# A gated cross-attention block with experts: expert chunks of 512 tokens, combine weights spread by DMA, and the routing of batches 0 to 3 placed inside attention

## The chip, the cores and the metric

The kernel runs on one core of one Trainium2 chip. The time is the device time of one execution in microseconds, the median of several runs. A core has TensorE (PE; its weight loads are shown apart as PEld), VectorE (DVE), ScalarE (ACT), GpSimd (POOL) and SyncE (SP), which here only issues DMAs. Each engine runs its own list in order, and they meet at semaphores. All code here is written by hand for each engine, with its waits.

## What is computed

Eight batches of 256 tokens, 128 wide. First attention with 16 heads of width 8 over a context, with a linear bias that also masks; then a gate and 16 experts of width 64, of which each token uses two, beside one shared expert of width 128.

```python
# attention, q from the normalised x, k = v = ctx
scores = einsum('bhtd,bhsd->bhts', qh, kh) / sqrt(dh) + bias      # bias: -inf where s > t
x = x + tanh(g_xattn) * einsum('bhts,bhsd->bhtd', softmax(scores), vh)
# experts
xf = layernorm(x)
p = softmax(xf @ gate_w.T); s = p + gate_b
keep = the 2 of 4 groups of 4 experts with the largest sum of their two best s
idx = top 2 of s within keep;  combine = one_hot(idx) * p[idx]
h = silu(xf @ We1 + be1) * (xf @ We3 + be3)
y = sum over experts of combine * (h @ We2 + be2)
z = silu(xf @ ws1 + bs1) * (xf @ ws3 + bs3) @ ws2 + bs2
out = x + tanh(g_ffn) * (y + z)
```

## The kernel before

**Attention.** A batch is four units of four heads (`UPB` = 4), and a unit's scores are made in two halves. TensorE computes scores into bank_s only to find their maxima (`scores`, L1107 to L1120), VectorE reduces them (`maximum`, L593), POOL puts the maxima into the rows of qcat (`shift`), TensorE transposes those again (`second`, L1130), VectorE copies them to q2T (`second_q`, L586), and TensorE computes the transposed scores with the maxima taken off into bank_st (`scores_t`). ScalarE takes the exponential (`exponent`, L966), TensorE multiplies by the values (`values`, L1157 and L1161), and the outputs are transposed (`outputs`, L1172), normalised on VectorE (onorm, L816) and added to xs on POOL (`residual`, L444). The functions `body` on each engine spell out the order of one batch, unit by unit, with older units (one to four back) mixed in; `batches` calls it for b = 0 to 8, where b = 8 is the drain.

**Routing.** In batch 7 and in the drain, VectorE takes the statistics of the new x (`tile_stats_2`, `merge_stats_2`, `variance_2`), POOL raises them to the power -1/2 and normalises (L470, L477, L480), TensorE transposes the tokens (`tokens_t`, L1191) in groups (`ROUTED`), ScalarE copies the high part (`high`, xTh) and VectorE the rest (`low`, xTl). The logits are made expert by token (`logits`, L1201 to L1203), copied by ScalarE (`log_out`) and transposed back (`by_token`). `keep_warm` is filler for TensorE. Softmax is in shares; `choose` picks two experts per token in 7 pieces per batch, on VectorE.

**Experts.** A batch of 256 tokens is nine chunks (`CH`: eight of two experts each and the shared one). For each chunk TensorE's `hidden` makes six products in fp32r: high weights by high and low tokens, low weights by high tokens, for We1 and for We3 (L1316 to L1318). `spread` (L1327) multiplies the combine weights cT by a 0/1 matrix, so that each expert's weight stands on its 64 partitions. ScalarE takes Silu (L1056) and copies the spread weights (L1070), VectorE forms u (L929), POOL multiplies u by the spread weights to hid (L522), and TensorE's `down` adds w2 times hid in fp32 (L1338; two records per product) to ps_y, with one bias product be2r per batch. There are three slots (`SLOTS`) of each buffer. `choose` of the next batch runs between the u of a batch. At the end of a batch ScalarE moves y (L1063), TensorE transposes it (L1366), VectorE adds it to xs (L915), and SP sends 128 KB out (L366).

## Time and profile before

| | before |
|---|---|
| median of three runs | 262.94 us (261.96 to 263.34) |
| the profiled execution | 263.3 us, its span 261.4 us |
| TensorE busy | 238.7 us, 91% of the span |
| VectorE busy | 209.6 us, 80% |
| ScalarE busy | 162.2 us, 62% |
| POOL busy | 130.0 us, 50% |
| DMA | 6.34 MB, almost all in the first 20 us |

The busy shares are means over stages with different limits. Matmuls are pipelined and their ends are modelled, so their starts say more than their durations. The page also has the granted clock of TensorE in 40 slices: full, except for two slices a little beyond the middle, where it is at half.

### The profile page before, as it was taken

What the parts mean: (1) busy time and instruction counts of PE and PEld (TensorE: products, weight loads), DVE (VectorE), ACT (ScalarE), POOL (GpSimd) and SP (SyncE); (2) the same over time, 40 slices, a digit from 0 to 9 for tenths busy, and PEclk for the clock granted to TensorE, in tenths of its full rate; (3) what the DMA queues carried; (4) which work ended last, traced back from release to release, by engine and by line L of the source; (5) the groups of instructions that cost most, each with busy time, mean ns of one, the idle gap of its engine ahead of it and who ended that gap; (6) DMA issues with size and microseconds to landing.
All of it is one profiled execution on the core that took longest, in us unless ns stands there. A gap on an engine that the chain in (4) does not pass through costs nothing.

```text
span 261.4 us, 8238 instructions
## 1 busy us (share of the span) xinstructions
PE 238.7 (91%) x2770; PEld 175.9 (67%) x2770; DVE 209.6 (80%) x621; ACT 162.2 (62%) x311; POOL 130.0 (50%) x231
## 2 busy tenths in 40 slices
PE   8768999999999999998866999999999999999993
PEld 2435666666666666665533468898989898989892
DVE  6888999888998989889664399797969797979541
ACT  3226878998888888888742164555555555564651
POOL 2765255566756566317763105353535353535451
PEclk9999999999999999999995599999999999999998
DMA  7990000000000000000000000000000000000000
GB/s 213 293 238 1 3 3 8 4 3 0 6 3 3 0 3 4 3 4 4 3 3 0 0 1 0 4 20 4 20 0 20 0 20 0 20 0 20 3 21 20
DMA packets 12571, 6.34 MB, mean 24 GB/s; under 512 B 4521, under 2 KB 12284, under 8 KB 12540
## 3 DMA queue, kind: packets, MB, share of 16 engines
q1 hardware_dynamic: 12246, 5.48, 8.1%
q8 instruction: 20, 0.33, 0.5%
q10 hardware_dynamic: 294, 0.44, 0.5%
q14 instruction: 11, 0.09, 0.1%
HBM read 4.87 MB, written 1.05 MB: 23 GB/s over the span
## 4 chain that ended last, share of the span: by engine, by line
PE 40%; DVE 37%; issue 12%; ACT 3%; POOL 3%; DVEq 2%; DMA 1%; POOLq 0%; ACTq 0%
DVE negmax L593 9%; PE bank_av L1157 5%; PE bank_av L1338 4%; PE bank_s L1091 3%; PE bank_t L1104 3%; DVE u L929 3%; PE bank_t L1130 3%; PE bank_st L1091 2%; DVE choice L754 2%; PE bank_av L1161 2%; PE bank_ot L1172 2%; PE bank_t L1316 2%; DVE choice L766 2%; PE bank_st L1142 2%; PE bank_t L1318 1%
## 5 line engine op out<-in xcount | busy, mean ns | idle before, releaser
L522 POOL TENSOR_TENSOR hid<-u,spreadc 128x256 f32<-128x256 f32 x64 | 46.9, 738 | 63.9 <-DVE u L929 43.7
L593 DVE TENSOR_REDUCE negmax<-bank_s 128x6 f32<-128x768 f32 x64 | 60.7, 949 | 6.3 <-PE bank_s L1120 5.0
L966 ACT ACTIVATE prob<-bank_st 128x768 f32<-128x768 f32 x64 | 52.2, 816 | 13.8 <-PE bank_st L1146 13.7
L1338 PE MATMUL bank_av<-hid,w 128*128 128x256 f32 x144 | 45.1, 396 | 0.8 <-POOL hid L522 0.2
L1056 ACT ACTIVATE s<-bank_t,bcol 128x256 f32<-128x256 f32 x48 | 22.8, 475 | 31.9 <-PE bank_t L1318 31.9
L960 ACT COPY qkT<-bank_t 128x1024 bf16<-128x1024 bf16 x32 | 32.2, 1008 | 6.0 <-PE bank_t L1104 6.0
L929 DVE SCALAR_TENSOR_TENSOR u<-bank_t,bcol,s 128x256 f32<-128x256 f32 x48 | 23.1, 481 | 14.5 <-ACT s L1056 14.2
L1316 PE MATMUL bank_t<-xTh,w13h 128*128 (+1 forms) x96 | 34.3, 357 | 0.4 <-ACT spreadc L1070 0.2
L1318 PE MATMUL bank_t<-xTh,w13l 128*128 (+1 forms) x96 | 27.1, 282 | 0.0
L1317 PE MATMUL bank_t<-xTl,w13h 128*128 (+1 forms) x96 | 26.9, 280 | 0.0
L1091 PE MATMUL bank_s<-maskb 64*128 64x128 bf16 x256 | 18.4, 219 | 7.4 <-DVE negmax L593 6.0
L1338 PEld LDWEIGHTS bank_av<-hid,w 128*128 128x128 f32 x144 | 21.8, 189 | 4.2 <-POOL hid L522 3.0
L1091 PEld LDWEIGHTS bank_s<-maskb 64*128 64x128 bf16 x256 | 8.4, 94 | 21.4 <-issue 19.9
L425 POOL TENSOR_SCALAR qcat<-negmax 128x8 bf16<-128x8 f32 x28 | 6.5, 232 | 32.0 <-DVE negmax L600 31.8
L1157 PE MATMUL bank_av<-prob,vcat 128*32 128x256 f32 x256 | 20.9, 399 | 0.0
L1217 PE MATMUL bank_av<-warm 128*128 128x512 bf16 x55 | 19.1, 485 | 1.2 <-DVE warm L530 1.2
L1316 PEld LDWEIGHTS bank_t<-xTh,w13h 128*128 128x128 f32 x96 | 18.2, 189 | 2.5 <-issue 0.9
L1091 PE MATMUL bank_st<-maskb 64*128 64x128 bf16 x256 | 18.3, 218 | 1.4 <-ACT prob L966 1.4
L1317 PEld LDWEIGHTS bank_t<-xTl,w13h 128*128 128x128 f32 x96 | 18.1, 189 | 0.9
L1318 PEld LDWEIGHTS bank_t<-xTh,w13l 128*128 128x128 f32 x96 | 18.1, 189 | 0.0
L1142 PE MATMUL bank_st<-q2T,qkT 53*128 53x256 bf16 x128 | 18.0, 271 | 0.0
L1120 PE MATMUL bank_s<-qkT 51*128 51x256 bf16 x128 | 17.9, 267 | 0.0
(161 smaller groups left out, 620.0 us busy)
## 6 DMA issues: line engine op xcount, KB each, us to landing
w<-We_in SPq DMA_DIRECT2D x3, 512.0 KB, 5.0
y_out<-outb SPq DMA_DIRECT2D x8, 128.0 KB, 1.8
xs<-x_in SPq DMA_DIRECT2D x1, 896.0 KB, 6.6
cs<-ctx_in SPq DMA_DIRECT2D x1, 896.0 KB, 9.2
spreadf<-spread_in SPq DMA_DIRECT2D x1, 512.0 KB
maskf<-masks_in ACTq DMA_DIRECT2D x1, 320.0 KB, 4.2
w<-ws_in SPq DMA_DIRECT2D x3, 64.0 KB, 3.8
xs<-x_in SPq DMA_DIRECT2D x1, 128.0 KB, 3.0
```

Source lines behind the costliest of these rows:

```text
L522: g.tensor_tensor(hid[:, slot, :], u[:, slot, :], spreadc[:, slot, :], ALU.mult).then_inc(hid_done, 1)
L593: v.tensor_reduce(negmax[:, j % 2, 2 * a:2 * a + 2, :], bank_s[:, :, 0:3 * P].rearrange("p h (n s) -> p h n s", s=P), AX_X, ALU.max, negat ...
L929: v.scalar_tensor_tensor(target[:, k % SLOTS, :], ps_h[k % SLOTS][:, SEQ:2 * SEQ], bcol[:, CH + k:CH + k + 1], s1[:, k % SLOTS, :], ALU.ad ...
L960: s.copy(qkT[:, j, :, :], ps_t).then_inc(qk_ready, 1)
L966: s.activation(prob[:, j % 2, 2 * a:2 * a + 2, :], bank_st[:, :, 0:3 * P], ACT.Exp).then_inc(exp_done, 1)
L1091: mm(blocks, spread[rows, :], edge[rows, :].unsqueeze(1).to_broadcast([ROWS, 2, ROWS]), start=part == 0, stop=False, skip_group_check=True)
L1142: mm(bank_st[:, p, 0:SEQ], qkT[rows, j, a, SEQ:SEQ + P], q2T[rows, j % 2, a, :], start=False, stop=True, skip_group_check=True)
L1157: mm(bank_av[h * QUAD:(h + 1) * QUAD, 0, 0:SEQ], vcat[:, odd, 0, HPU * j + h, :], prob[:, j % 2, h, 0:SEQ], start=True, stop=False, skip_g ...
L1316: mm(target, w13h[:, m, k, :], xTh[:, tokens], start=True, stop=False, skip_group_check=True)
L1317: mm(target, w13h[:, m, k, :], xTl[:, tokens], start=False, stop=False, skip_group_check=True)
L1318: last = mm(target, w13l[:, m, k, :], xTh[:, tokens], start=False, stop=True, skip_group_check=True)
L1338: last = mm(ps_y, w2[:, k, :], hid[:, k % SLOTS, :], start=k == 0, stop=k == RCH, skip_group_check=True)
```

## The change

- The expert stage works on four groups of 512 tokens (`TG`), 36 chunks in all, unrolled. u has 13 buffers, hid 4, and the PSUM pairs for h1 and h3 are two slots of two banks. In groups 0 to 2 the shared expert comes first (`expert_of`), and its u goes straight into `down`. The table `DOWNS` says how many `down` have been issued by step t: one until t = 12, then about two per step until they trail `hidden` by two (`LAG`).
- The spread products, their matrix (512 KB of input) and ScalarE's copies go. Instead ScalarE writes the transposed weights of a group to cx, SP stores them in DRAM (`combine_scratch`) and reads them back with a source repeated over 64 partitions, two DMAs for each pair of chunks, into six buffers cb.
- The statistics, power, normalising (now on ScalarE), transposes and hi/lo split of batches 0 to 5, and the logits of batches 0 to 3, are placed in attention, one batch at a time (batch b - 2 or b - 3 in the `body` of b). Logits are made token by expert, six small products per batch, so there is no transposing back. The token transposes and logits use the upper half of bank_t2, whose lower half `second` writes and `second_q` reads; the waits say that nobody reads while TensorE writes there.
- `choose` runs twice for eight tiles each, in eight pieces: in the last units of attention and the first hidden, and at t = 14 to 17. The drain is written out: units of attention with `hidden(0)` to `hidden(3)` between them. `keep_warm` goes there.
- Small weights are transposed in batch 0, and the low parts of the weights are made in batches 1 to 6.

```diff
-SLOTS = 3
+SLOTS = 2
+U_BUFS = 13
+H_BUFS = 4
+CB_BUFS = 6
+LAG = 2
+DRAIN = 4
+WEIGHTS_AT = (6, 8, 20, 27)
+OUT_AT = (17, 22, 30)
+DOWNS = (0,) * 4 + (1,) * 9 + (2, 4, 5, 7, 9, 11, 13, 15, 17, 19, 21)
...
+            def send_weights(g):
+                sp.wait_ge(ct_ready, 2 * g + 2)
+                sp.dma_start(scratch[g], cx[:, g % 2, :]).then_inc(cx_sent, 16)
+                sp.wait_ge(cx_sent, 16 * (g + 1))
+                rows = scratch[g].rearrange("(c e) t -> e c t", e=EPC)
+                for part in range(RCH // CB_STEP):
+                    n = RCH // CB_STEP * g + part
+                    wait(sp, hid_done, CB_STEP * (n - CB_BUFS + 1))
+                    for e in range(EPC):
+                        source = rows[e, part * CB_STEP:(part + 1) * CB_STEP, :].unsqueeze(0)
+                        sp.dma_start(cb[e * INTER:(e + 1) * INTER, n % CB_BUFS, :, :],
+                                     source.to_broadcast([INTER, CB_STEP, TG])).then_inc(cb_in[n % CB_BUFS], 16)
...
             def second_q(b, j):
                 n = UPB * b + j
                 dve.wait_ge(t2_done, n + 1)
+                if j == 0:
+                    wait(dve, xt_done, b - 2)
+                if j == 1:
+                    wait(dve, logit_done, min(b - 2, EARLY_LOGITS))
...
+                    if b == B - 1 and j == 0:
+                        softmax_end(0)
+                    if b == B - 1 and j == 2:
+                        choose(0, 0)
...
+                    if 1 <= b < 7 and j == 3:
+                        low_weights(b - 1)
+                    if 2 <= b < 2 + EARLY:
+                        if j == 0:
+                            tile_stats_2(b - 2)
+                        if j == 1:
+                            merge_stats_2(b - 2)
+                            variance_2(b - 2)
+                        if j == 3:
+                            shift_2(b - 2)
+                    if 3 <= b and j == 1:
+                        low(b - 3)
+                    if b == B - 2 and j == 3:
+                        softmax_start(0)
...
+            second_q(B - 1, 3)
+            choose(0, 1)
+            choose(0, 2)
+            gated(0)
+            low(EARLY - 1)
+            choose(0, 3)
+            unit_pair_out(B - 1, 1)
+            gated(1)
+            choose(0, 4)
+            choose(0, 5)
+            gated(2)
+            choose(0, 6)
+            choose(0, 7)
+            gated(3)
+            unit_pair_out(B - 1, 3)
...
+            exponent(B - 1, 2, 0)
+            normalised(EARLY - 1)
+            gate(0)
+            exponent(B - 1, 2, 1)
+            outputs(B - 1, 1)
+            exponent(B - 1, 3, 0)
+            high(EARLY - 1)
+            gate(1)
+            exponent(B - 1, 3, 1)
+            outputs(B - 1, 2)
+            gate(2)
+            outputs(B - 1, 3)
+            gate(3)
...
+                    if 3 <= b and j == 1:
+                        tokens_t(b - 3)
+                    if 3 <= b < 3 + EARLY_LOGITS and j == 2:
+                        early_logits(b - 3)
...
+            def hidden(c):
+                g, k, slot = c // CH, expert_of(c), c % SLOTS
+                tokens = slice(TG * g, TG * (g + 1))
+                wait(pe, u_done, c - SLOTS + 1)
...
+                for m, done in enumerate((h1_done, h3_done)):
+                    target = ps_h[slot][m]
+                    mm(target, w13h[:, m, k, :], xTh[:, tokens], start=True, stop=False)
+                    mm(target, w13h[:, m, k, :], xTl[:, tokens], start=False, stop=False)
+                    mm(target, w13l[:, m, k, :], xTh[:, tokens], start=False, stop=True).then_inc(done, 1)
...
+            for t in range(DRAIN, CHUNKS + LAG):
+                if t < CHUNKS:
+                    hidden(t)
+                if t == 9:
+                    tokens_t(EARLY)
+                if t == 12:
+                    last_logits()
+                if t in WEIGHTS_AT:
+                    weights_t(WEIGHTS_AT.index(t))
+                for d in range(downs_through(t - 1), downs_through(t)):
+                    down(d)
+                if t in OUT_AT:
+                    y_transposed(OUT_AT.index(t))
+            y_transposed(NG - 1)
```

## Rows read from the trace of the kernel before

**Rows 1.** Windows: length, busy us and count per engine, granted clock, DMA share, GB/s.

```profile
13.40:125.55 112.15, 103.90 (x1867) 68.36 (x1868) 100.64 (x235) 89.08 (x130) 65.41 (x135) 1.00 0.06 16
125.55:151.75 26.20, 21.42 (x171) 11.01 (x170) 14.18 (x65) 10.52 (x23) 10.97 (x19) 0.74 0.01 1
151.75:255.20 103.45, 100.31 (x680) 90.97 (x679) 83.46 (x291) 57.89 (x152) 46.23 (x63) 1.00 0.03 10
```

**Rows 2.** Windows of batches 5 and 6, from first maximum to first maximum.

```profile
84.64:98.74 14.10, 13.71 (x252) 9.00 (x248) 12.96 (x31) 11.56 (x17) 9.32 (x20) 1.00 0.01 2
98.74:112.27 13.53, 13.25 (x250) 9.02 (x248) 11.48 (x23) 11.56 (x17) 6.88 (x17) 1.00 0.02 4
```

**Rows 3.** Timeline in the transition: start, us, engine, line, instruction, idle before it.

```profile
135.33 0.20 PEld L1191 LDWEIGHTS bank_t<-cst,xh 128*128 128x128 f32 x2 [1.90 <-POOL xh L480]
```

**Rows 4.** Timeline of TensorE late in the expert stage.

```profile
252.80 0.59 PE L1338 MATMUL bank_av<-hid,w 128*128 128x256 f32 x2
...
253.94 0.28 PE L1327 MATMUL bank_st<-cT,spreadr 128*128 128x256 f32 x1
254.06 0.59 PE L1338 MATMUL bank_av<-hid,w 128*128 128x256 f32 x2
```

**Rows 5.** Timeline of TensorE: two logit products of 512 columns in a row.

```profile
130.13 0.39 PE L1201 MATMUL bank_s<-xTh,gwT 128*16 128x512 f32 x1
130.35 0.40 PE L1202 MATMUL bank_s<-xTh,gwT 128*16 128x512 f32 x1
```

**Rows 6.** Groups by line and shape: count, busy us, mean ns, idle before.

```profile
L966 ACT ACTIVATE prob<-bank_st 128x768 f32<-128x768 f32 x64 | 52.2, 816 | 13.8 <-PE bank_st L1146 13.7
L929 DVE SCALAR_TENSOR_TENSOR u<-bank_t,bcol,s 128x256 f32<-128x256 f32 x48 | 23.1, 481 | 14.5 <-ACT s L1056 14.2
L1056 ACT ACTIVATE s<-bank_t,bcol 128x256 f32<-128x256 f32 x48 | 22.8, 475 | 31.9 <-PE bank_t L1318 31.9
L1070 ACT COPY spreadc<-bank_st 128x256 f32<-128x256 f32 x40 | 14.6, 365 | 0.0
L613 DVE BATCH_NORM_STATS2 stats<-xs 128x6 f32<-128x128 f32 x16 | 3.7, 279 | 0.6 <-POOL xs L444 0.6
L783 DVE TENSOR_TENSOR w13l<-w,w13h 128x384 fp32r<-128x384 f32 x6 | 3.3, 549 | 0.0
L647 DVE TENSOR_TENSOR xTl<-bank_t,xTh 128x512 fp32r<-128x512 f32 x3 | 2.1, 685 | 2.6 <-ACT xTh L986 2.6
L986 ACT CAST xTh<-bank_t 128x512 fp32r<-128x512 f32 x3 | 1.8, 591 | 2.6 <-PE bank_t L1191 2.6
L647 DVE TENSOR_TENSOR xTl<-bank_t,xTh 128x256 fp32r<-128x256 f32 x2 | 0.8, 425 | 4.4 <-ACT xTh L986 4.4
```

**Rows 7.** The same view for POOL.

```profile
L522 POOL TENSOR_TENSOR hid<-u,spreadc 128x256 f32<-128x256 f32 x64 | 46.9, 738 | 63.9 <-DVE u L929 43.7 <-ACT spreadc L1070 12.8 <-PE bank_av L1338 6.3
L444 POOL TENSOR_TENSOR xs<-onorm,xs 128x128 f32<-128x128 f32 x16 | 7.3, 456 | 13.7 <-DVE onorm L816 13.7
```

**Rows 8.** Timeline of ScalarE where the first Silu comes.

```profile
152.56 1.28 ACT L1056 ACT_TABLE_LOAD   x1
153.85 0.47 ACT L1056 ACTIVATE s<-bank_t,bcol 128x256 f32<-128x256 f32 x1
```

**Rows 9.** Timeline of VectorE's choose beside POOL.

```profile
157.54 0.73 POOL L522 TENSOR_TENSOR hid<-u,spreadc 128x256 f32<-128x256 f32 x1 [0.50 <-DVE u L929]
157.57 0.75 DVE L714 TENSOR_TENSOR rank<-narrow 128x32 f32<-128x32 f32 x1
...
158.46 0.19 DVE L718 TENSOR_TENSOR rank<-equal,cst 128x32 f32<-128x32 f32 x1
```

**Rows 10.** A DMA issue of the page (KB each, us to landing), and an early window.

```profile
y_out<-outb SPq DMA_DIRECT2D x8, 128.0 KB, 1.8
...
6.50:13.00 6.50, 5.08 (x40) 2.62 (x39) 5.81 (x15) 1.40 (x4) 4.71 (x8) 1.00 1.14 293
```

**Rows 11.** Timeline at the end of the span.

```profile
257.24 0.47 ACT L1063 ACTIVATE yT<-bank_av,bcol 128x256 f32<-128x256 f32 x1 [1.36 <-PE bank_av L1338]
```

More of the change, by code:

```diff
@@ L310, in back @@
             return b + (j - steps) // per, (j - steps) % per
-        def routed(group):
-            first, last = ROUTED[group]
-            return slice(SEQ * first, SEQ * last), slice(0, SEQ * (last - first))
         def exists(b):
@@ L652, in _, with part_tiles @@
             shift, total, inv = (one[:, n, :] for n in range(3))
-            def softmax_start(part, past):
-                first, last = SHARES[part]
-                n, m = slice(TPB * first, TPB * last), TPB * (last - first)
-                dve.wait_ge(logit_done, [group for group, to in enumerate(ROUTED) if to[0] < last][-1] + 1)
-                v.tensor_reduce(shift[:, n], ps_logit[:, n, :], AX_X, ALU.max, negate=True).then_inc(soft_step, 1)
+            def part_tiles(part):
+                return slice(*PARTS[part])
@@ L679, in add_bias @@
+                v.tensor_tensor(biased[:, n, :], p_val[:, n, :], gateb[:, :].unsqueeze(1).to_broadcast(all_e(part)),
                                 ALU.add).then_inc(soft_done, 1)
[L682 to L686 removed]
@@ L752, in choose @@
+                    v.scalar_tensor_tensor(limited, hot, MASKED, limited, ALU.mult, ALU.add).then_inc(choose_step, 1)
+                if piece == 5:
                     dve.wait_ge(choose_step, past + 14)
-                    for n in range(TPB):
-                        last = v.scalar_tensor_tensor(numbered[:, n:n + 1, :], limited[:, n:n + 1, :],
-                                                      best[:, n:n + 1], numbers, ALU.is_equal, ALU.mult)
-                    last.then_inc(choose_step, 1)
+                    v.tensor_reduce(most, limited, AX_X, ALU.max).then_inc(choose_step, 1)
@@ L941, in _ @@
+            finish(NG - 1)
         @block.scalar
@@ L1074, in _, with gate @@
-            repeated(act, experts)
+                    if b == 4 and j == 1:
+                        act.wait_ge(be2_in, 16 * 3)
+                        s.copy(be2r[:, :], be2f[:, :]).then_inc(be2_hi, 1)
+                    if b == B - 2 and j == 3:
+                        softmax_exp(0)
+            batches(act, body)
+            def gate(c):
+                k, slot = expert_of(c), c % SLOTS
+                act.wait_ge(h1_done, c + 1)
+                wait(act, u_done, c - SLOTS + 1)
+                s.activation(s1[:, slot, :], ps_h[slot][0], ACT.Silu, bias=bcol[:, k:k + 1]).then_inc(silu_done, 1)
@@ L1213, in by_token, with last_logits @@
+            def last_logits():
+                pe.wait_ge(xtl_ready, len(STAT_GROUPS))
+                for n in range(*PARTS[1]):
+                    last = logits(n, ps_logit_last[:, n - PARTS[1][0], :])
                 last.then_inc(logit_done, 1)
@@ new lines, in y_transposed @@
+            def y_transposed(g):
+                pe.wait_ge(y_out, g + 1)
+                wait(pe, out_ready, g)
+                pe.wait_ge(ct_ready, 2 * NG if g == NG - 1 else 2 * sum(at <= OUT_AT[g] for at in WEIGHTS_AT))
+                for n in range(GT):
+                    last = transpose(ps_yt[:, n * P:(n + 1) * P], yT[:, n * P:(n + 1) * P], ident)
+                last.then_inc(yt_done, 1)
+            scores_t(B - 1, 2, 0)
+            outputs(B - 1, 0)
+            hidden(0)
+            scores_t(B - 1, 2, 1)
```

769 lines of the change are left out of this document (355 added, 414 removed).

## The prediction

> **What bounds the kernel now.** I read the stage windows first. They cut the span at the last row maximum of attention, the first expert product and the last one: 125.55 us of start and attention, 26.20 of transition, 103.45 of experts, and the 6.20 that are left are the tail [rows 1]. The profiled run took 263.3 us for its span of 261.4, so 1.9 us lie outside; the median of the runs is 0.4 below it, and I carry both offsets to the end. Then each stage for itself. In attention TensorE and VectorE take turns on bank_s: a maximum of 0.95 us, then the scores for the next. A batch with 12.96 us of VectorE work takes 14.10, one with 11.48 takes 13.53 [rows 2]; so up to about 92% busy VectorE work is cheap (1.48 us cost 0.57), and beyond that it should cost its whole length and more. The transition is a chain through all engines: residual, statistics, power, normalise on POOL, transposes, logits, and so on. Its mean granted clock is 0.74 [rows 1], so TensorE spends much of it on the lower of its two levels (1.2 against 2.4 GHz), after waits for POOL such as one of 1.90 us [rows 3]. In the expert stage TensorE never rests: one chunk of 256 tokens every 1.26 us, with 0.12 us from one one-pass product to the next [rows 4]; 72 of these make 90.9 of the 103.45 us, the rest are transposes, bias products and small waits.
>
> **The change, part by part.** (1) *Chunks of 512 tokens.* Six products of one pass each at 512 columns follow one another 0.22 us apart [rows 5], so hidden() costs 1.32 us where two halves took 12 x 0.118 = 1.42. The fp32 product down() takes what is left of 1.263 us after seven one-pass products of 0.118: 0.44 at 256 columns, by doubling 0.865 at 512. The spread product falls away (2 x 0.118 per 512 tokens). A chunk costs 2.19 us of TensorE against 2.53, and 36 chunks save 12.3. ScalarE loses the copy of the spread weights (0.365 us each). VectorE's u grows from 0.48 to 0.75, for xTl takes 0.26 more for 256 more columns; Silu grows from 0.475 to 0.69, as ScalarE's copies do between 256 (0.365) and 512 columns (0.591) [rows 6]. POOL's hid grows from 0.74 to about 1.28 at the slope between its 128 and 256 columns, 0.456 and 0.738 [rows 7]; below 2.19, so off the path.
>
> (2) *Routing inside attention.* Per batch from b = 2 VectorE gets two statistics (0.28 each), two merges, variance and shift (short ones, 0.16 to 0.19 as the shortest in [rows 9]), and from b = 3 low (0.425) [rows 6]: 1.64 us. The low weights (0.55 a piece) go from two pieces in each of batches 3 to 5 to one in each of batches 1 to 6. Softmax of part 0 and choose piece 0 fall into batches 6 and 7, and batch 7 loses the four sets of statistics that it had. Net VectorE work: batch 1 -0.4, batch 2 +1.8, batches 3 to 5 +1.1 each, batch 6 +2.6, batch 7 -0.6. At 92% busy this gives about 15.3 us for batches 3 to 5 (14.1 of work, +1.2 each), 15.3 for batch 6 (+1.8), +1.0 for batch 2 and -0.2 for batch 1, in all +6.2. Two waits are new, because ps_xt and ps_logit share bank_t2 with q2T's source: second_q of j = 0 waits for the token transposes, and low behind it waits for ScalarE's copy (0.37), while the next maximum queues behind both; second_q of j = 1 waits for six logit products (six weight loads at about 0.12 us, 0.7). What lies in the shadow of the 0.95 us maximum is hidden. I take 0.6 and 0.5 us left over, five and four times: +5.0. Part of that is in the 8% already, so I book +10 for attention, between +5 (waits hidden) and +15 (TensorE's 1.0 us per batch on top). The last maximum then ends at 135.6. Residual and power on POOL and the normalising on ScalarE (0.6 per batch, ScalarE is 82% busy in [rows 2]) have room. The weight DMAs have landed before they are wanted a batch earlier.
>
> (3) *The transition* is replaced by the last units of attention with hidden(0) to hidden(3) between them. ScalarE is what ends last here. Its order alternates Exp and Silu, and a change of function costs a table load of 1.28 us [rows 8]: Silu, Exp, Silu, Exp, Silu make five. Four exponentials at 0.82 [rows 6], four Silu at 0.69, four copies at 0.37 of the kind of spreadc, two normalisings of 0.3 and 6.4 of loads are 14.5 us; TensorE has only some 11.4 there (6.2 of attention work and four hidden). VectorE adds choose pieces 1 to 7 for eight tiles, with low(5) waiting for ScalarE in front of them, and gated(3) comes after piece 7. I get hidden(5), which needs gated(3), 16.8 us after the last maximum: 152.4, with five chunks already done. The one load here begins at 152.56 and Silu at 153.85, so 1.28 us is all that it costs ScalarE; that a switch costs more where it also waits for what runs before it is part of rival (b).
> The Trainium skill (ScalarE: Activation LUTs, What ACT_TABLE_LOAD costs) gives about 2.66 us for every switch, a load and a drain. By that the five would cost 6.9 us more; the trace does not agree, for its 1.28 us hold all of the time between the two activations.
>
> (4) *From hidden(5) to the last down.* 31 x 1.32 + 36 x 0.865 + four bias products (0.9) + 32 transposes (3.8) + 24 small logit products (2.8) + four token transposes (0.5) = 80.0 us. On top, stalls. With two PSUM slots, hidden(c) waits for gated(c-2); that chain (0.66 + 0.17 + 0.69 + 0.75 and semaphores) is 2.4 of 2.64 us, so statistics, low and normalising of the last batches stick out by 2.4 us. The two table loads at t = 12, for softmax and back, lie beside the small logit products. Then choose for part 1 runs while POOL is busy with hid: a VectorE operation with two SBUF inputs that is 0.19 us alone took 0.75 when it started beside hid, and ended with it [rows 9]. Hid of 1.28 us, twice per step of 3.05 us, makes each of the four steps at t = 14 to 17 about 4.4 us for VectorE; over them and softmax I book 5.0 us, between 1 and 9. Last, the weights of group 3: weights_t(3) is at t = 27 and down(27) wants them at t = 29, 4.4 us of TensorE work later. The path is a copy (0.59), a DMA to DRAM (1.8 as y_out's), two broadcasts of 256 KB, and hid: y_out's 128 KB land in 1.8, and 384 KB more at the start's 293 GB/s are 1.3 [rows 10]; I take 2.9 for the broadcasts, 0.8 for issue and hand-over and 1.3 for hid, so 7.4 and a stall of 3.0, between 0 and 6. Groups 0 to 2 have 9 us or more. Stalls 10.4; the last down ends at 152.4 + 80.0 + 10.4 = 242.8.
>
> (5) *The tail.* From the start of the last yT activation to the end of the span are 4.2 us [rows 11]. At 512 columns the activation, two more transposes and the result add 0.7, the pipeline's end 0.2: 5.1. Span 247.9, run 249.8, median **249.5**.
>
> **Rivals.** *(a) The stalls are hidden*: attention grows by 5, the choose phase and group 3 cost 2 together. These two were booked at 8 of the 10.4, so 249.5 - 5 - 6 = 238.5. For it: before, the stage lost only 103.45 - 90.9 us to choose, bias products and transposes together. Against it: hid is now nearly twice as long and POOL catches up without a rest. *(b) More sticks*: attention +15, and each of the five table switches costs almost 0.8 us on top of its 1.28, since the engine has to run empty ahead of it: 249.5 + 5 + 4 = 258.5. For it: a fixed order on all engines, in which nothing can go ahead of a late piece; against it: the one switch that the trace has. By the figure of ScalarE: Activation LUTs in the Trainium skill this rival would come out at 261. *(c) The spread is bound by the transfers, slower than before*: 16 pairs of broadcasts write 8.4 MB. The start of the kernel moved 293 GB/s at best [rows 10]; at that a pair takes 1.8 us, against 4.4 us of TensorE work. It decides from about 6.0 us a pair on (85 GB/s), for then 16 pairs from about 160 us on end where the kernel ended before. If 64 reads of the same DRAM row slow it to 75 GB/s, 16 x 7.0 = 112 us give some 275. No row shows such reads. *(d) Attention alone eats it*: if every batch from 2 on pays VectorE, TensorE and both waits in series, some 4 us more in each of six batches, 273; the batch of 14.10 us with both engines over 90% busy shows that they overlap, which speaks against it. *(e)* The change does nothing: excluded, since 64 spread products and 64 copies of ScalarE go.
>
> **How the numbers follow.** Forecast 0.45, (a) 0.27, (b) 0.18, (c) 0.05, (d) 0.05. A measurement here can tell 0.5% (1.3 us) from no change. The range runs from 237 (a little under (a)) to 261 (above (b)); outside are (c), (d) and the ends of (a). Faster by over 0.5%: 0.87, within it 0.03 (the upper end of (b)), slower 0.10.
>
> **What would show it.** Right: batches 3 to 6 take 15 to 16 us from maximum to maximum; eight table loads in the whole run, five of them within 16 us of the last maximum; pitch of hidden and one down 2.19 us from t = 31 on; a gap of some 3 us before the first down of group 3; two-input VectorE operations near 1 us beside hid of 1.28. TensorE's clock stays at its upper level from attention to the end. Wrong: the attention batches stay at 14 (the waits were free), or a pair of broadcasts over 4.4 us, with POOL waiting for DMA all along, or hid over 2.2 us, which would make POOL the bound.

## The result, and the profile after

The changed kernel takes **250.7 us** (median of four runs, 250.65 to 252.18) against 262.86 for the one before: a ratio of 0.956, with a 95% interval of 0.954 to 0.959. It is 4.4% faster, and the forecast was 249.5. Every time given is the median of the fast runs; a run over 1.5% above the fastest of its kernel counts as slow, and of all runs only one does. The profiled execution has a span of 248.8 us where 247.9 were forecast. That agreement hides larger errors with opposite signs, so I read the stages one by one.

The windows of the changed kernel, cut at the last row maximum, at hidden(5) and at the end of the last down, then batches 4 and 6 (length, busy us and count for PE, PEld, DVE, ACT and POOL, granted clock, DMA share, GB/s):

```profile
14.80:130.77 115.97, 107.20 (x1899) 72.31 (x1902) 104.50 (x265) 93.73 (x150) 63.69 (x132) 1.00 0.03 8
130.77:150.99 20.22, 16.55 (x138) 10.43 (x131) 11.14 (x36) 15.64 (x22) 1.37 (x4) 0.83 0.00 1
150.99:243.85 92.86, 86.49 (x318) 56.81 (x316) 43.11 (x81) 32.21 (x50) 42.38 (x34) 0.94 0.44 101
...
71.76:86.73 14.97, 14.26 (x259) 9.92 (x258) 13.60 (x37) 12.91 (x22) 9.73 (x21) 1.00 0.01 2
...
101.68:117.16 15.48, 14.78 (x267) 10.45 (x266) 13.43 (x34) 12.71 (x21) 7.74 (x18) 1.00 0.01 3
```

| stretch | forecast | measured | difference |
|---|---|---|---|
| start to the end of the last maximum | 135.6 | 130.77 | -4.8 |
| from there to hidden(5) | 16.8 | 20.22 | +3.4 |
| hidden(5) to the end of the last down | 90.4 | 92.86 | +2.5 |
| tail | 5.1 | 4.95 | -0.15 |

Where the time came from: for that I take a mark that both kernels have, the last activation, because the cut at 255.20 in [rows 1] lies ahead of the last downs.

```profile
244.04 0.69 ACT L1107 ACTIVATE w<-bank_st,bcol 128x512 f32<-128x512 f32 x1 [2.59 <-PE bank_st L1385]
```

From the last maximum to that mark it was 131.7 us (125.55 to 257.24, [rows 1] and [rows 11]); now it is 113.3 (130.77 to 244.04), which is 18.4 us less. Attention ends 5.2 us later than it did, since it now carries the routing: batches 4 and 6 are the rows that answer to [rows 2], 14.97 and 15.48 us where two batches took 14.10 and 13.53. From the mark to the end of the span it is 4.76 us, 0.6 more than before. Together, -18.4 + 5.2 + 0.6, the span is 12.6 us shorter.

Groups and DMA issues of the page after (the last number of a group is the idle time before it, and what ended it):

```profile
L543 POOL TENSOR_TENSOR hid<-u,cb 128x512 f32<-128x512 f32 x32 | 40.9, 1293 | 43.7 <-DVE u L937 18.4
L1011 ACT ACTIVATE prob<-bank_st 128x768 f32<-128x768 f32 x64 | 52.1, 815 | 10.9 <-PE bank_st L1209 10.3
...
L937 DVE SCALAR_TENSOR_TENSOR u<-bank_t,bcol,s 128x512 f32<-128x512 f32 x18 | 13.5, 749 | 27.2 <-ACT s L1095 25.6
L1095 ACT ACTIVATE s<-bank_s,bcol 128x512 f32<-128x512 f32 x18 | 12.4, 688 | 28.3 <-PE bank_s L1364 28.3
...
cb<-combine_scratch SPq DMA_DIRECT2D x32, 256.0 KB, 5.7
...
y_out<-w SPq DMA_DIRECT2D x4, 256.0 KB, 2.8
```

The estimated durations of the new instructions hold: hid 1.293 (1.28 forecast), u 0.749 (0.75), Silu 0.688 (0.69). The exponential is what it was [rows 6]. What none of the estimates had is the 5.7 us from issue to landing of a broadcast.

TensorE's timeline, at three places: the transition, the start of group 3, and two late chunks.

```profile
137.70 0.29 PE L1152 MATMUL bank_st<-maskb 64*128 64x128 bf16 x4 [2.38 <-ACT prob L1011]
...
139.88 0.76 PE L1362 MATMUL bank_t<-xTh,w13h 128*128 128x512 f32 x1 [1.09 <-DVE xTl L672]
140.44 0.63 PE L1363 MATMUL bank_t<-xTl,w13h 128*128 128x512 f32 x1
140.87 0.63 PE L1364 MATMUL bank_t<-xTh,w13l 128*128 128x512 f32 x1
...
219.29 0.40 PE L1364 MATMUL bank_t<-xTh,w13l 128*128 128x512 f32 x1
224.11 2.04 PE L1385 MATMUL bank_st<-hid,w 128*128 128x512 f32 x2 [4.42 <-POOL hid L543]
225.16 1.42 PE L1362 MATMUL bank_s<-xTh,w13h 128*128 128x512 f32 x1
226.38 0.63 PE L1363 MATMUL bank_s<-xTl,w13h 128*128 128x512 f32 x1
...
232.71 0.79 PE L1362 MATMUL bank_s<-xTh,w13h 128*128 128x512 f32 x1
...
234.96 0.80 PE L1362 MATMUL bank_t<-xTh,w13h 128*128 128x512 f32 x1
```

Three things are to be seen. First, TensorE stands twice in the transition (2.38 us for an exponential, 1.09 us for the low part of the tokens) and once, for 4.42 us, ahead of group 3. Secondly, behind the second stop of the transition and behind the one ahead of group 3 the products follow one another 0.43 us apart instead of 0.23: that is the lower of the two clock levels (1.2 GHz), and the page has it as dips in its 40 slices.

```profile
PEclk9999999999999999999999589997999999995998
```

The first dip (slices 23 and 24) is the transition, the next (slice 28) the chunks behind the last logits, and the third the start of group 3. Thirdly, the steady pitch is 2.25 us (232.71 to 234.96), 0.06 above the forecast.

### The profile page after: what moved, and what is told of

The parts are those of the page before. It is cut to its first block, busy times and chain, and to the rows that moved or that the text cites. A ratio compares the mean times of both kernels' runs of the same rounds, so it can differ in the third digit from the quotient of the medians.

```text
span 248.8 us, 6409 instructions
## 1 busy us (share of the span) xinstructions
PE 221.1 (89%) x2411; PEld 144.5 (58%) x2413; DVE 171.3 (69%) x416; ACT 146.5 (59%) x228; POOL 115.4 (46%) x185
## 4 chain that ended last, share of the span: by engine, by line
PE 58%; DVE 23%; issue 8%; ACT 6%; DMA 1%; POOL 1%; DVEq 0%; ACTq 0%; POOLq 0%
DVE negmax L619 11%; PE bank_st L1385 7%; PE bank_av L1385 6%; PE bank_av L1220 4%; PE bank_t L1362 4%; PE bank_s L1152 3%; PE bank_t L1165 3%; PE bank_t L1364 3%; PE bank_t L1363 3%; PE bank_s L1362 3%; PE bank_s L1364 3%; PE bank_s L1363 3%; PE bank_t L1193 2%; PE bank_st L1152 2%; DVE q2T L612 2%
## 5 line engine op out<-in xcount | busy, mean ns | idle before, releaser
L543 POOL TENSOR_TENSOR hid<-u,cb 128x512 f32<-128x512 f32 x32 | 40.9, 1293 | 43.7 <-DVE u L937 18.4
L937 DVE SCALAR_TENSOR_TENSOR u<-bank_t,bcol,s 128x512 f32<-128x512 f32 x18 | 13.5, 749 | 27.2 <-ACT s L1095 25.6
L1095 ACT ACTIVATE s<-bank_s,bcol 128x512 f32<-128x512 f32 x18 | 12.4, 688 | 28.3 <-PE bank_s L1364 28.3
L937 DVE SCALAR_TENSOR_TENSOR u<-bank_s,bcol,s 128x512 f32<-128x512 f32 x18 | 13.4, 747 | 21.9 <-ACT s L1095 12.9
L1095 ACT ACTIVATE s<-bank_t,bcol 128x512 f32<-128x512 f32 x18 | 12.4, 686 | 24.9 <-PE bank_t L1364 24.9
L1152 PE MATMUL bank_s<-maskb 64*128 64x128 bf16 x256 | 18.4, 219 | 9.5 <-DVE negmax L619 7.2
L1385 PE MATMUL bank_st<-hid,w 128*128 128x512 f32 x32 | 17.3, 646 | 4.4 <-POOL hid L543 4.4
L1362 PE MATMUL bank_t<-xTh,w13h 128*128 128x512 f32 x36 | 19.7, 549 | 1.4 <-DVE xTl L672 1.1
L1362 PE MATMUL bank_s<-xTh,w13h 128*128 128x512 f32 x36 | 19.7, 546 | 0.0
L1165 PE MATMUL bank_t<-identb,qcat 128*128 128x128 bf16 x128 | 16.3, 222 | 2.0 <-DVE qcat L599 2.0
L1385 PE MATMUL bank_av<-hid,w 128*128 128x512 f32 x32 | 16.2, 615 | 0.0
```

Source lines behind the costliest of these rows:

```text
L543: g.tensor_tensor(hid[:, r % H_BUFS, :], u[:, c % U_BUFS, :], cb[:, part % CB_BUFS, r % CB_STEP, :], ALU.mult).then_inc(hid_done, 1)
L937: v.scalar_tensor_tensor(u[:, c % U_BUFS, :], ps_h[slot][1], bcol[:, CH + k:CH + k + 1], s1[:, slot, :], ALU.add, ALU.mult).then_inc(u_don ...
L1095: s.activation(s1[:, slot, :], ps_h[slot][0], ACT.Silu, bias=bcol[:, k:k + 1]).then_inc(silu_done, 1)
L1152: mm(blocks, spread[rows, :], edge[rows, :].unsqueeze(1).to_broadcast([ROWS, 2, ROWS]), start=part == 0, stop=False, skip_group_check=True)
L1165: last = transpose(ps_t[:, a, at:at + P], cat[:, odd, t, HPU * j + 2 * a:HPU * j + 2 * a + 2, :] .rearrange("p h r -> p (h r)"), identb[:, :])
L1362: mm(target, w13h[:, m, k, :], xTh[:, tokens], start=True, stop=False)
```

## The experiments

They are in order of what they test. "h5" is the distance from the start of the last row maximum to hidden(5), 21.18 us in the changed kernel (20.22 from the end of that maximum). Four kernels leave something of the computation out or change it; it is said where they stand. Batch 0 took between 14.87 and 16.27 us from one run to another in stretches that no edit but one touched, so a difference of 1 us between two kernels means little unless the stages show it.

### The start of group 3

**Weights three chunks earlier.**

```diff
-WEIGHTS_AT = (6, 8, 20, 27)
+WEIGHTS_AT = (6, 8, 20, 24)
```

> The weights of group 3 are transposed at step t = 24 instead of 27; nothing else changes. Theory: in the changed kernel TensorE waits 4.42 us for the first hid of group 3, and then works some 5 us at the lower clock, 3.0 us lost; with three steps (6.7 us) of lead both vanish, 250.7 - 7 = 243.7 us (243 to 245), the granted clock stays up from 175 us on, and POOL's wait for cb falls from 14.0 to under 7 us. Prediction's step: a stall of 3.0 us, so 247.7. Rival: the transfers only collide with those of group 2 and the wait shows up elsewhere, 249 to 251.

Measured: **243.82 us**, ratio 0.928 (0.922 to 0.933), that is 6.9 less than the changed kernel. TensorE's timeline at the same place:

```profile
220.78 1.02 PE L1385 MATMUL bank_st<-hid,w 128*128 128x512 f32 x2
221.24 0.79 PE L1362 MATMUL bank_s<-xTh,w13h 128*128 128x512 f32 x1
```

No idle stands before the first down of the group, and the chunks behind it run at the upper clock. From hidden(29) to hidden(31) it is 5.49 us (218.98 to 224.47) where the changed kernel has 13.05 (217.72 to 230.77). So the one late start costs 4.42 us of waiting **and** about 3.0 us at the lower clock: hidden(30) to hidden(31) takes 5.61 against 3.23, and the first down to hidden(30) 1.05 against 0.46. The wait was in my sum, with 3.0 us, and the clock behind it was not.

**One pair of broadcasts at a time.** SyncE's and POOL's timeline of the changed kernel show the path of group 3's weights:

```profile
216.29 0.31 SPq L388 DMA_DIRECT2D combine_scratch<-prob  x1
217.86 5.14 SPq L396 DMA_DIRECT2D cb<-combine_scratch  x8
...
222.70 3.71 POOL L543 TENSOR_TENSOR hid<-u,cb 128x512 f32<-128x512 f32 x3 [7.95 <-DMA cb<-combine_scratch]
```

The write to DRAM takes 1.57 us, the eight broadcasts take 5.14 us to issue (0.64 each), and POOL starts 4.84 us after the first. Is it the bandwidth, shared by eight, that makes the first ones late? In the next kernel SyncE goes on only after the first routed product of the group. (The expectation speaks of four broadcasts that this product needs. A pair of chunks is two of them, 512 KB: two are in flight here, not four. No row shows its 331 GB/s.)

```diff
                 for part in range(RCH // CB_STEP):
                     n = RCH // CB_STEP * g + part
+                    if g == NG - 1 and part == 1:
+                        sp.wait_ge(hid_done, RCH * g + 1)
```

> As the changed kernel, but SyncE issues group 3's second and later pairs of broadcasts only after the first routed product of that group, so that four of them (1 MB) are in flight instead of eight when TensorE waits. The changed kernel's first product of group 3 starts 4.84 us after the first broadcast is issued (217.86 to 222.70). Theory, the eight share the bandwidth and delay the first four: that time falls to 3.5 to 4.2 us (1 MB at the 331 GB/s of the busiest stretch is 3.2 us). Rival, issuing four at 0.64 us each and the landing of the last one (2.8 us, as a block of the output takes) set it: 4.6 to 4.9 us as before. The whole kernel is no faster by either, 250.5 to 253, since the second pair now starts later.

Measured: 252.7 us in one run. SyncE's and POOL's timeline, and the view of DMA issues in the stretch of the first ones:

```profile
219.79 10.24 SPq L398 DMA_DIRECT2D cb<-combine_scratch  x8
...
224.92 2.48 POOL L545 TENSOR_TENSOR hid<-u,cb 128x512 f32<-128x512 f32 x2 [8.23 <-DMA cb<-combine_scratch]
```

```profile
cb<-combine_scratch SPq DMA_DIRECT2D x2, 256.0 KB, 4.2
```

From the first issue to the product it is 5.13 us, no less than the 4.84 with eight in flight, so the theory of the shared bandwidth falls. The rival said 4.6 to 4.9 and is nearer, but its working (four issues and a landing of 2.8) is wrong too: it is one more issue, 0.64 us, and a landing of 4.2. The changed kernel says the same of its own eight, in the view of cb from 214 to 232 us:

```profile
DMA to landing us min/median/max: 3.6/5.5/7.0
```

The first of them lands 3.6 us after its issue and the last 7.0, though they are issued 0.64 us apart: what is issued behind a broadcast does not delay it, and what is ahead of it seems to. From 221.4 to 229.4 (the last is issued at 222.4) one lands each 1.15 us, which is about 230 GB/s. A broadcast of 256 KB with little beside it takes 4.2 us to land, where y_out's 256 KB take 2.8 in the other direction. Why it takes longer (the source row is read again for each of 64 partitions) was not tested.

### The transition

**Exp in place of the first four Silu.** The values of these four chunks are therefore not those of the reference; everything else is done.

```diff
-                s.activation(s1[:, slot, :], ps_h[slot][0], ACT.Silu, bias=bcol[:, k:k + 1]).then_inc(silu_done, 1)
+                s.activation(s1[:, slot, :], ps_h[slot][0], ACT.Exp if c < DRAIN else ACT.Silu, bias=bcol[:, k:k + 1]).then_inc(silu_done, 1)
```

> Leaves out Silu for the first four chunks: their activation is Exp, on the same tiles, so that those chunks hold wrong values and four of the eight table loads go (5.1 us of ScalarE). Theory: ScalarE's alternation sets the end of the transition; the fifth hidden starts 5 to 7 us earlier, the clock stays up there, 244 to 246 us. Rival 1: VectorE's choose and the token chain end at the same time, so that 2 us or less come back, 248.5 to 250. Rival 2, the figure of ScalarE: Activation LUTs in the Trainium skill (2.66 us for a switch): four switches are 10.6 us, down to 240.

Measured: **247.21 us**, ratio 0.943 (0.938 to 0.948). Four table loads are gone (5.1 us of ScalarE), h5 falls from 21.18 to 17.36, and the granted clock stays at 1.00 where it was 0.84 and 0.60. So the loads hold up 3.8 us of the chain, part of it by way of the clock. That is less than the 5 to 7 us expected, and more than the 2 us of the first rival; the 10.6 us of the second do not appear. The windows 134 to 140 and 140 to 146 us, of the changed kernel and then of this one:

```profile
134.00:140.00 6.00, 2.52 (x33) 1.41 (x33) 3.53 (x12) 5.56 (x8) 0.00 (x0) 0.84 0.00 0
140.00:146.00 6.00, 6.00 (x35) 3.63 (x36) 3.66 (x12) 4.41 (x6) 0.46 (x1) 0.60 0.01 3
```

```profile
134.00:140.00 6.00, 3.88 (x44) 2.36 (x44) 4.50 (x15) 2.93 (x5) 0.37 (x1) 1.00 0.01 3
140.00:146.00 6.00, 6.00 (x60) 4.17 (x55) 5.63 (x16) 3.65 (x6) 0.09 (x1) 1.00 0.00 0
```

ScalarE was busy for 5.56 of 6.00 us and TensorE for 2.52; without the loads it is 2.93 and 3.88.

**One table load, by order.** The same can be had with the whole computation, if ScalarE makes all exponents of batch 7 first. TensorE's hidden(2) and hidden(3) and VectorE's gated(0) move behind the pieces of attention in the same way, choose pieces 6 and 7 of part 0 go to t = 4 and 5, and the first weights_t from t = 6 to 7. ScalarE's part:

```diff
-            gate(0)
             exponent(B - 1, 2, 1)
             outputs(B - 1, 1)
             exponent(B - 1, 3, 0)
             high(EARLY - 1)
-            gate(1)
             exponent(B - 1, 3, 1)
             outputs(B - 1, 2)
-            gate(2)
+            gate(0)
+            gate(1)
             outputs(B - 1, 3)
+            gate(2)
             gate(3)
```

> After the last row maximum, ScalarE runs all of its exponents and copies of batch 7 ahead of the first Silu, so the drain holds one table load (1.28 us) instead of five; VectorE normalises and copies ahead of the first gated product, and TensorE's order follows. Theory, the switches are the path (four loads gave back 3.8 us when their Silu was replaced by an exponential): hidden(5) starts 16 to 18 us after the last row maximum instead of 21.2, the gap ahead of group 3's first down stays (2 us of waiting and the lower clock behind it), and the time is 245.5 to 247.5. Rival, VectorE's chain of sums, normalised copies and statistics of batch 7 ends as late as ScalarE does: under 1.5 us is gained, 249 to 250.7. Second rival, the first gated products now come later and hold back the first hidden chunks: the same 249 to 250.7, but with TensorE waiting on VectorE or on u at chunks 4 to 8.

Measured: **250.11 us**, ratio 0.953 (0.950 to 0.955), and h5 is 21.87. The theory missed: nothing is gained beyond the scatter (249.0 to 251.6), though four loads are gone as before. ScalarE's timeline of this kernel:

```profile
140.30 0.81 ACT L1011 ACTIVATE prob<-bank_st 128x768 f32<-128x768 f32 x1 [3.57 <-PE bank_st L1209]
...
142.15 1.28 ACT L1095 ACT_TABLE_LOAD   x1
143.45 0.69 ACT L1095 ACTIVATE s<-bank_s,bcol 128x512 f32<-128x512 f32 x1
```

The last exponential waits 3.57 us for its scores. In TensorE's list these stand behind hidden(1), which waits for the low part of the tokens; and now every Silu stands behind that exponential. The first Silu comes at 143.45 where it came at 134.75, and VectorE waits 5.5 us for it. The time that the loads had taken became waiting on the other engines' lists.

**Two further moves, in the lists of the other two engines.**

```diff
             outputs(B - 1, 1)
-            hidden(1)
             scores_t(B - 1, 3, 1)
             values(B - 1, 2, 1)
+            hidden(1)
             outputs(B - 1, 2)
...
             choose(0, 1)
-            choose(0, 2)
             low(EARLY - 1)
+            choose(0, 2)
             choose(0, 3)
```

> The changed kernel with the drain's order of the 237.99 us version and nothing else of it: one table load, the last scores ahead of the second hidden chunk, low ahead of choosing; group 3's weights still at t = 27. Theory, the loads cost what they hold up, once the order lets the exponents go first: hidden(5) starts 16.3 to 18 us after the last row maximum instead of 21.2, no granted clock under 0.9 before 152 us, and the time is 245.5 to 247.5, with the gap ahead of group 3 as before. Rival, the 238 us came from what was changed with it (logits split, group 3): 249 to 250.7.

Measured: **244.86 us**, ratio 0.935 (0.931 to 0.939), h5 = 16.45. Its ScalarE timeline and the same two windows:

```profile
137.28 0.81 ACT L1011 ACTIVATE prob<-bank_st 128x768 f32<-128x768 f32 x1 [0.37 <-PE bank_st L1209]
...
138.49 1.28 ACT L1095 ACT_TABLE_LOAD   x1
139.79 0.69 ACT L1095 ACTIVATE s<-bank_s,bcol 128x512 f32<-128x512 f32 x1
```

```profile
134.00:140.00 6.00, 5.07 (x66) 2.97 (x63) 3.93 (x14) 4.92 (x8) 0.00 (x0) 1.00 0.00 0
140.00:146.00 6.00, 5.81 (x39) 4.38 (x40) 5.08 (x13) 3.39 (x6) 0.46 (x1) 1.00 0.01 3
```

Two moves are worth 5.3 us over the run before, and with it 5.8 over the changed kernel; what each gives by itself was not tried. The wait for scores is 0.37 us, TensorE is busy for 5.07 us where it was for 2.52, and the clock stays at 1.00 in both windows. Loads, waits and clock are one chain here: with Exp in the place of Silu the loads went and the order stayed, and 3.8 us came back; taken out by an order that puts every Silu behind a late exponential, they brought nothing.

### Choosing beside POOL

**Without pieces 1 to 6 of part 1** (groups 2 and 3 then get no sensible choice of experts; the remaining pieces, transposes and broadcasts run).

```diff
-                if 14 <= t < 18:
-                    choose(1, 2 * t - 28)
-                    choose(1, 2 * t - 27)
+                if t == 14:
+                    choose(1, 0)
+                if t == 17:
+                    choose(1, 7)
```

> Leaves out pieces 1 to 6 of choose for the second half of the tokens, which then take the first half's weights: about 19 VectorE operations with some 8 us go from steps 14 to 17. The prediction booked 5.0 us for their collisions with POOL's hid; if that holds, 245.5 to 247. What the trace of the changed kernel suggests: the two-input operations do wait for hid (1.16 to 1.31 instead of 0.2 to 0.3 us), but in time that VectorE had free; then 249.7 to 250.7, and hidden's pitch at t = 14 to 17 is unchanged within 0.3 us.

Measured: 251.6 us (249.72 to 252.35), ratio 0.955 (0.950 to 0.961). From hidden(13) to hidden(18) it is 17.13 us (169.53 to 186.66), the same as in the changed kernel (168.15 to 185.28). Choosing costs nothing there. (The time lies 0.9 us above the expected range; batch 0 took 15.90 us instead of 14.87.) POOL's and VectorE's timeline of the changed kernel show that the slow-down itself is real:

```profile
174.91 2.63 POOL L543 TENSOR_TENSOR hid<-u,cb 128x512 f32<-128x512 f32 x2 [0.84 <-DVE u L937]
175.19 1.16 DVE L734 TENSOR_TENSOR narrow<-minmax 128x32 f32<-128x32 f32 x1
176.28 1.31 DVE L735 TENSOR_TENSOR narrow<-minmax 128x32 f32<-128x32 f32 x1
...
181.63 1.32 POOL L543 TENSOR_TENSOR hid<-u,cb 128x512 f32<-128x512 f32 x1
181.85 0.29 DVE L765 TENSOR_REDUCE best<-choice 128x8 f32<-128x128 f32 x1
182.17 0.93 DVE L767 TENSOR_TENSOR choice<-choice,best 128x128 f32<-128x128 f32 x1
```

An operation with two inputs that needs 0.19 us alone takes 1.16 and 1.31 and ends with the hid beside it, while a reduction of one input takes its usual 0.29 in the middle of one. The Trainium skill (SBUF — State Buffer, SBUF: two separate sides) says that VectorE's operations with two SBUF inputs and GpSimd's that read SBUF share a pair of ports as an exclusive lock; the trace agrees. But TensorE sets the pitch at these steps with two downs in each, and VectorE has only one u of 0.75 us due in 3.1 to 3.4 us.

### Attention

**Without the logits of batches 0 to 3** (zeros in their place).

```diff
-                    if 3 <= b < 3 + EARLY_LOGITS and j == 2:
-                        early_logits(b - 3)
...
-                    if 3 <= b < 3 + EARLY_LOGITS and j == 2:
-                        logit_copy(b - 3)
...
-                if j == 1:
-                    wait(dve, logit_done, min(b - 2, EARLY_LOGITS))
```

> Leaves out the logits of batches 0 to 3 (24 products, four copies and the waits of second_q on them); softmax of that half runs on zeros. Prediction's step: 0.5 us of wait in each of four batches, so batches 3 to 6 take 14.5 instead of 15.0 and the whole 248.7. Theory from the trace: TensorE is the nearer bound in attention (95% busy by record), so each batch gives back the whole 0.7 us of products: 14.3 a batch, 247.9. Rival: VectorE is the bound there, nothing comes back, 250.2 to 250.9.

**Without the statistics, power and shift of batches 0 to 5** (1 and 0 in their place, so that the tokens are not normalised).

```diff
-                    if 2 <= b < 2 + EARLY:
-                        if j == 0:
-                            tile_stats_2(b - 2)
-                        if j == 1:
-                            merge_stats_2(b - 2)
-                            variance_2(b - 2)
-                        if j == 3:
-                            shift_2(b - 2)
```

> Leaves out the second normalisation's statistics, its power and its shift for batches 0 to 5 (reciprocal deviation 1 and shift 0 in their place). That takes about 1.3 us of VectorE's work from each of batches 2 to 7 and nothing from TensorE. Theory, in batches 3 to 6 of the changed kernel TensorE sets the pitch (its windows show it busy for 14.3 of 15.0 us): under 0.2 us is gained a batch, batches 3 to 6 take 14.7 to 15.0 us each, and the time is 249 to 250.7. Rival, VectorE's row is as full and sets it: 0.6 to 1.3 us a batch, 13.7 to 14.4 us each, and the time is 243 to 247.

Measured: **248.59 us** (0.947, 0.941 to 0.952) without the logits, and **250.59 us** (0.956, 0.953 to 0.959) without the statistics. Batch 4, which takes 14.97 us with TensorE busy for 14.26 and VectorE for 13.60 in the changed kernel, in the first and in the second:

```profile
72.91:87.47 14.56, 13.93 (x253) 9.19 (x252) 13.56 (x36) 12.80 (x21) 9.72 (x21) 1.00 0.01 2
```

```profile
71.65:86.61 14.96, 14.30 (x260) 9.90 (x256) 12.97 (x30) 12.81 (x22) 9.10 (x20) 1.00 0.01 2
```

Six small products less on TensorE (0.33 us of it) shorten the batch by 0.41. Seven operations less on VectorE (0.63 us of it; I had said 1.3) shorten it by 0.01. Batches 3 to 6 lose 0.40 us each on average without the logits; without the statistics, three of them stay as they are and one is 0.28 us longer. So TensorE's work counts there, and VectorE's does not. By the time alone the first kernel does not tell two causes apart: batch 4 is 14.56 us, next to the 14.5 that a wait of 0.5 us would give (the edit takes out the wait of second_q too) and further from the 14.3 of the theory. But in batch 4 of the changed kernel the view of waits lists no wait of VectorE for logits; its only one is 0.6 us for scores. Its 2.1 us in all are not from attention alone: hidden(13) to hidden(14) takes 2.16 us instead of 3.55, h5 is 20.29, and batch 0 is 1.3 us longer.

### Versions that put the gains together

**The first reordered drain with the weights at 24.**

> The reordered drain of the run beside it and group 3's weights started three chunks earlier. Theory, the two costs are separate stretches and add up: its time is that of the run beside it less the 6.9 us which the earlier weights gave alone (250.7 to 243.8), 238.5 to 241. Rival, the costs share something (the clock's lower level appears elsewhere, or the earlier start finds no work to take up): 241.5 to 243.8.

Measured: 242.38 us (241.38 to 243.16; a fourth run, of 245.41, is left out), ratio 0.923 (0.919 to 0.927): 7.7 less than without the earlier weights, which gave 6.9 alone. The range of 238.5 to 241 was missed, since it counted on the gain that the reordered drain did not bring.

**With three small edits on top**: batch 0 waits for the gating weights a little later, the last logits are made in two halves, and the first group's output comes one chunk later.

```diff
-OUT_AT = (17, 22, 30)
+OUT_AT = (18, 22, 30)
...
-                if t == 12:
-                    last_logits()
+                if t in (11, 12):
+                    last_logits(t - 11)
```

> The reordered drain, group 3's weights three chunks earlier, batch 0 waiting for the gating weights at its first output and not at the last head's products, the last batches' 16 tiles of logits in two halves over two chunks, and the first group's output one chunk later. Theory: the first two give 238.5 to 241, and the three small edits at most 1 us each where the trace shows 0.6 to 1.2 us of stall (batch 0, chunk 13 behind the logits, the wait for y of group 0): 236.5 to 240. Rival, the small stalls only move: no faster than the run with the drain and the weights alone, within 0.5 us of it.

Measured: 241.15 us (240.61 to 241.57), ratio 0.919 (0.917 to 0.922). This is 1.2 less, and above the 236.5 to 240 that were expected. Two stretches of the profile are shorter than in the kernel before it, whose profile is of the run of 245.41. One is h5, 18.93 against 21.89, which none of the three edits touches; there the granted clock stayed at 1.00 this time. The other is hidden(11) to hidden(14), 7.67 us against 9.24. It may be the logits in halves, but the kernel of 244.86 us, which has none of the three edits, has 7.66 too. The other two edits bring nothing that can be seen: hidden(17) to hidden(20) is 11.61 against 11.29, and batch 0 takes 15.36, within what it takes without the edit. The same order kept the clock in one kernel and lost it in another; why was not settled.

**The best of all**: this, with the two moves on TensorE and VectorE.

> The kernel with all three edits of the last call (241.15), with TensorE doing the last scores and values of batch 7 ahead of the second hidden chunk, and VectorE the low part of the tokens ahead of choosing. There the last exponent waited 2.9 us for scores that stood behind the second hidden chunk, which waited for the low part; and the first Silu came after it. Theory, that order was what ate the gain of the single table load: the first Silu starts 3 to 4 us earlier, hidden(5) 15 to 17 us after the last row maximum instead of 18.9, and the time is 237.5 to 239.5. Rival, the order was not it (hidden bank release by u, or VectorE's chain, sets the pace): hidden(5) still at 18.5 to 19, 240.6 to 241.6.

Measured: **237.99 us** (237.45 to 238.32), ratio **0.905** (0.900 to 0.909) to the kernel before, 5.1% below the changed kernel. h5 is 16.47. It is 6.9 us below the kernel that has this order of the drain and neither the earlier weights nor the three small edits (244.86), and the earlier weights alone gave 6.9. The two costs lie in separate stretches and add up.

## Why the prediction was right, and where it was not

The time was right to 1.2 us, the sign of the change too, and the stages that gain were named. Point by point:

- **(1) Chunks of 512 tokens: right.** The durations of hid, u and Silu hold within 0.02 us, and the steady pitch is 2.25 where 2.19 was forecast. The difference is hidden(): its products follow one another 0.23 us apart and not 0.22, so it takes 1.40 us instead of 1.32. Over 36 chunks that is some 2 of the 12.3 us that were to be saved. (Doubling the 0.437 us of down at 256 columns gives 0.87, not 0.865, which changes nothing.)
- **(2) Attention: mis-sized, and by a wrong bound.** It was booked at +10 and came out at +5.2, the lower end that was given. The step that failed is "beyond that it should cost its whole length and more", said of VectorE above 92%. It came from two batches in [rows 2] that differ by 1.48 us of VectorE work, but those rows differ on TensorE too, 13.71 against 13.25, in a batch that is over 97% full of TensorE in both. Either column could have explained 0.57 us of pitch, and the runs speak for TensorE: in batch 4, 0.33 us of its work less gave 0.41, and 0.63 of VectorE's gave 0.01. Batch 2 goes past the 92%; here it is before and after:

```profile
42.04:56.05 14.01, 13.06 (x246) 8.92 (x246) 11.86 (x29) 12.49 (x19) 8.48 (x20) 1.00 0.02 5
```

```profile
42.84:56.80 13.96, 13.70 (x257) 9.04 (x252) 13.07 (x35) 11.43 (x18) 9.61 (x20) 1.00 0.02 4
```

  VectorE has 1.21 us more to do, 94% of the batch, and the batch is 0.05 us shorter where 1.0 more was booked. Without the statistics it has 0.63 us less to do than that, and the batch takes 13.87. (TensorE went from 93% to 98% of this batch in the same step, so there it had room before; what set the pitch of batch 2 then stays open.) The work was over-sized as well: batch 4 has 13.60 us of it, against 12.96 in [rows 2], so 0.6 more and not 1.1. The two new waits, booked at 5.0, hardly show: in batch 4 the only wait of TensorE that the view of waits lists is 0.5 us for maxima.
- **(3) The transition: 3.4 us short.** Eight table loads and five of them in the drain are right, and each holds 1.28 us. On ScalarE's timeline of the changed kernel:

```profile
134.75 0.69 ACT L1095 ACTIVATE s<-bank_s,bcol 128x512 f32<-128x512 f32 x1
135.45 1.28 ACT L1011 ACT_TABLE_LOAD   x1
136.75 0.81 ACT L1011 ACTIVATE prob<-bank_st 128x768 f32<-128x768 f32 x1
```

  Silu ends at 135.44, and Exp starts 1.31 us later. The 0.8 us on top that rival (b) wanted does not exist. By the Trainium skill (ScalarE: Activation LUTs, What ACT_TABLE_LOAD costs), which gives 2.66 us for each, a switch would have held 1.38 more; here the trace does not agree. The step that failed is "ScalarE is what ends last here", with its work simply added to 14.5 us: it was busy for 15.6 of the 20.2, and waited for the rest. The loads also held up TensorE, which fell to its lower clock and gave its products late in turn. The run with the reordered drain, where h5 is 16.45, shows that such a time can be reached, but in another order and with one load instead of five.
- **(4) The stalls: 12.9 instead of 10.4, of other kinds.** The 2.4 for the last batches' statistics were 2.3. "Over them and softmax I book 5.0" was wrong: the slow-down of VectorE is as forecast, but it falls into free time, and it costs nothing that can be seen. The group 3 term was forecast at 3.0 and is 7.4. Of its path of 7.4 us, counted from the copy, 8.9 was measured: issue and landing of the broadcasts 4.84 instead of 3.7, two copies instead of one (+0.5), the rest -0.1. That makes a wait of 4.42, and the statement "TensorE's clock stays at its upper level from attention to the end" was wrong at this place, as it was in the transition: about 3.0 us follow at the lower level. Some 1.2 us more went to such a stretch behind the last logits, 0.8 to TensorE waiting for ScalarE's y of group 0, and the last 1.2 are in small differences of pitch.
- **(5) The tail: right**, 4.95 against 5.1.
- **The rivals.** (a) had the right view of attention and of choosing, but not of group 3. (b) was right that in a fixed order a late piece holds up all behind it, and wrong in its +15 for attention and in its price for a switch. (c) is not so, though its sign, a pair over 4.4 us, came true: a pair takes 4.8 us by itself, but the pairs overlap (one broadcast lands each 1.15 us, a pair each 2.3), and TensorE waits for a product with them only once, ahead of group 3. (d) and (e) are out by the measurement.

Errors of -4.8 in attention and +5.9 in the other two stages left 0.9 in the span. The forecast of the time was luckier than that of its parts.

## What to carry to other kernels

Where two batches are compared to learn which engine sets the pitch, look at every engine's busy column; if two of them differ, take work off one of them by itself before adding the difference up. A wait of TensorE is priced with what follows it, since here 4.4 us of waiting brought 3.0 us at the lower clock, and starting a transfer three chunks earlier gave back both. And in a fixed order over several engines a costly instruction (here a table load) is not won back by moving it alone: the lists of the others have to be moved with it, so that what it then waits for comes first there too.

## What the runs showed of the hardware that was not expected

- SyncE issues one of these broadcasts each 0.64 us (5.14 us for eight), and the first pair is usable 4.8 to 5.1 us after its first issue, whether two or eight are in flight. I had counted 3.7. Behind the first, one lands each 1.15 us.
- After its stops of 2.38 and 1.09 us in the transition, and of 4.42 us at group 3, TensorE ran at the lower of its two levels for several products (0.43 us apart instead of 0.23). A stop does not always bring this: in the kernel with Exp in place of Silu one of 2.01 us did not. And it came without a stop too, behind 24 products of 16 columns (165.55 to 168.15 us). Two windows of the changed kernel, TensorE busy throughout, its granted clock at 1.00 and then at 0.50:

```profile
166.00:168.00 2.00, 2.00 (x20) 2.00 (x19) 0.60 (x1) 1.04 (x1) 2.00 (x2) 1.00 1.05 227
```

```profile
170.00:172.00 2.00, 2.00 (x6) 1.27 (x4) 0.58 (x1) 1.28 (x2) 0.00 (x0) 0.50 0.35 103
```

  Not every kernel that has these products shows it: hidden(13) to hidden(14) took 3.55 us in the changed kernel and 2.16 in the one of 244.86 us.
- A VectorE operation of 0.19 us took up to 1.31 beside GpSimd's of 1.29, while a reduction of one input was not touched. The delay is as long as the other's instruction, so it grew with the chunk, from 0.75 us [rows 9].
